# First layer as three products, and transfers that subtract the mean and add the residual, in a fused recurrent kernel

## The diff under test

U and V of a tile are formed from three products instead of two of full depth. With the feature chunks 0, 1, 6, 7 of the weights called the outer ones and 2 to 5 the inner ones: S is the outer weights times the sum of the two halves of x, snapped to SBUF by ScalarE; U adds to S, in the same PSUM bank, differences of weights times the inner chunks of x; Y is sums of weights times the outer chunks of x, and V = S - Y on VectorE. The weight sums and differences are formed once in the prologue. The mean subtraction of tiles 2 and up is done by a transfer that spreads the negative mean over the tile and one that adds x to it; the residual is added by a transfer into the output tile. The orders of the period on ScalarE and TensorE are new, `Gb` is gone (Silu works in place), and the load of the global net's first weight goes to another buffer.

```diff
             def normalise(k):
                 ...
+                else:
+                    dve.wait_ge(s_xc[k % 3], 16 * ((k - 2) // 3 + 1))
+                    dve.tensor_mul(out=ct(xn[k % 3]), in0=ct(xn[k % 3]),
+                                   in1=MR[:, TT:2 * TT].unsqueeze(1).broadcast_to([P, NCH, TT])).then_inc(s_xn, 1)
+            def pair_sum(k):
+                dve.wait_ge(s_cast, k + 1)
+                ...
+                x = xnb[k % 2]
+                dve.tensor_add(out=xsum[:], in0=x[:, 0:4, 2:TT + 2], in1=x[:, 4:8, 2:TT + 2]).then_inc(s_xs, 1)
+            def v_part(k, j):
+                b, before, _ = slot[("v", k, j)]
+                if k >= 1:
+                    dve.wait_ge(s_pre, 8 * (k - 1) + 4 + j + 1)
+                dve.wait_ge(s_snap, 4 * k + j + 1)
+                dve.wait_ge(s_full[b], before + 1)
+                dve.tensor_sub(out=Vs[:, 2 * j:2 * j + 2, :], in0=shared(k)[:, 2 * j:2 * j + 2, :],
+                               in1=pb[b][:].rearrange("p (c t) -> p c t", c=2)).then_inc(s_uv, 1)
             def finish(k):
                 dve.wait_ge(s_tg, k + 1)
                 dve.wait_ge(s_ev, 4 * k + 4)
-                dve.tensor_mul(out=Gb[:], in0=Gb[:], in1=sv_[k % 2][:]).then_inc(s_f2, 1)
-                dve.wait_ge(s_f2, k + 1)
-                dve.wait_ge(s_xr[k % 2], 16 * (k // 2 + 1))
-                dve.tensor_add(out=xr[k % 2][:], in0=Gb[:], in1=xr[k % 2][:]).then_inc(s_fin, 1)
+                if k >= 2:
+                    dve.wait_ge(s_out[k % 2], 16 * (k // 2))
+                dve.tensor_mul(out=xr[k % 2][:], in0=Zb[:], in1=sv_[k % 2][:]).then_inc(s_fin, 1)
             ...
-            dve.tensor_scalar(out=w1n[:], in0=w1b[:, 2:6, :], scalar1=-1.0, scalar2=None,
-                              op0=ALU.mult).then_inc(s_w1n, 1)
+            dve.tensor_add(out=wy[:], in0=w1b[:, 0:4, :], in1=w1b[:, 4:8, :]).then_inc(s_wy, 1)
+            dve.wait_ge(s_wy, 1)
+            dve.tensor_sub(out=w1b[:, 4:6, :], in0=w1b[:, 4:6, :], in1=w1b[:, 0:2, :])
+            dve.tensor_sub(out=w1b[:, 2:4, :], in0=w1b[:, 2:4, :], in1=w1b[:, 6:8, :]).then_inc(s_wx, 1)
             ...
+                if k + 1 < NT:
+                    pair_sum(k + 1)
                 cycle2(k)
                 if k + 1 < NT:
                     scan(k + 1)
+                    for j in range(4):
+                        v_part(k + 1, j)
                 if k + 2 < NT:
                     normalise(k + 2)

 # SyncE and GpSimd queues
+            def mean_spread(k):
+                sync.wait_ge(s_mr, 16 * (k - 1))
+                sync.dma_start(out=ct(xn[k % 3]), in_=MR[:, 0:TT].unsqueeze(1).broadcast_to([P, NCH, TT])
+                               ).then_inc(s_nm[k % 3], 16)
+            def add_x(k):
+                pool.wait_ge(s_nm[k % 3], 16 * ((k - 2) // 3 + 1))
+                pool.dma_start(out=xn[k % 3][:], in_=xt[k], accum_op=ALU.add).then_inc(s_xc[k % 3], 16)
+            def add_residual(k):
+                pool.wait_ge(s_fin, k + 1)
+                pool.dma_start(out=xr[k % 2][:], in_=xt[k], accum_op=ALU.add).then_inc(s_xa[k % 2], 16)
             ...
-                    x_load(k + 2)
-                    mr_load(k + 2)
+                    mean_spread(k + 2)
+                if k + 3 < NT:
+                    mr_load(k + 3)
             ...
-            for k in range(1, NT):
-                halo(k)
+            for k in range(NT):
+                if k + 2 < NT:
+                    add_x(k + 2)
+                if k + 1 < NT:
+                    halo(k + 1)
+                if k >= 1:
+                    add_residual(k - 1)

 # ScalarE, one period
+            def snap(k, j):
+                act.wait_ge(s_sh, 4 * k + j + 1)
+                ...
+                bank = pb[slot[("u", k, j)][0]]
+                act.activation(out=shared(k)[:, 2 * j:2 * j + 2, :], in_=bank[:].rearrange("p (c t) -> p c t", c=2),
+                               func=AF.Copy).then_inc(s_snap, 1)
+                for j in range(4):
+                    gelu_pre(k, 1, j)
                 if k >= 1:
                     evict(k, 0)
-                gelu_pre(k, 1, 1)
-                if k >= 1:
                     evict(k, 1)
-                gelu_pre(k, 1, 2)
-                gelu_pre(k, 1, 3)
-                if k >= 1 and k + 1 < NT:
-                    evict(k, 2)
-                    cast_x(k + 1)
+                    if k + 1 < NT:
+                        cast_x(k + 1)
                 gelu2(k, 1, 0)
                 gelu2(k, 1, 1)
                 gelu3(k, 1)
-                if k >= 1 and k + 1 < NT:
+                tanh_k(k, 1)
+                if k >= 1:
+                    evict(k, 2)
+                    tanh_out(k - 1)
                     evict(k, 3)
                 ...
-                for j in range(4):
-                    if k + 1 < NT:
-                        gelu_u(k + 1, j)
-                    gelu_pre(k, 2, j)
-                    if k + 1 < NT:
-                        keep_uv(k + 1, j)
-                if k + 1 < NT:
-                    cast_scan(k + 1)
-                    gelu2(k + 1, 0, 0)
-                    gelu2(k + 1, 0, 1)
-                gelu2(k, 2, 0)
-                gelu2(k, 2, 1)
-                if k + 1 < NT:
-                    gelu3(k + 1, 0)
-                gelu3(k, 2)
-                if k + 1 < NT:
-                    tanh_k(k + 1, 0)
-                tanh_k(k, 2)
+                if k + 1 < NT:
+                    for j in range(4):
+                        snap(k + 1, j)
+                    gelu_pre(k, 2, 0)
+                    gelu_u(k + 1, 0)
+                    keep_u(k + 1, 0)
+                    gelu_pre(k, 2, 1)
+                    for j in range(1, 4):
+                        gelu_u(k + 1, j)
+                    keep_u(k + 1, 1)
+                    gelu_pre(k, 2, 2)
+                    gelu_pre(k, 2, 3)
+                    gelu2(k + 1, 0, 0)
+                    keep_u(k + 1, 2)
+                    keep_u(k + 1, 3)
+                    gelu2(k + 1, 0, 1)
+                    cast_scan(k + 1)
+                    gelu3(k + 1, 0)
+                    gelu2(k, 2, 0)
+                    tanh_k(k + 1, 0)
+                ...
+                gelu2(k, 2, 1)
+                gelu3(k, 2)
+                tanh_k(k, 2)

 # TensorE
+            def y_net(k, j):
+                bank, full = empty(("v", k, j))
+                x = xnb[k % 2]
+                product(bank, j, [(wy[:, n, :], x[:, c, 2:TT + 2]) for n, c in enumerate((0, 1, 6, 7))]
+                        ).then_inc(full, 1)
+            def s_net(k, j):
+                bank, _ = empty(("u", k, j))
+                if j == 0:
+                    pe.wait_ge(s_xs, k + 1)
+                product(bank, j, [(w1b[:, c, :], xsum[:, n, :]) for n, c in enumerate((0, 1, 6, 7))],
+                        whole_bank=True).then_inc(s_sh, 1)
+            def u_net(k, j):
+                bank, full = pb[slot[("u", k, j)][0]], s_full[slot[("u", k, j)][0]]
+                pe.wait_ge(s_snap, 4 * k + j + 1)
+                product(bank, j, [(w1b[:, c, :], xnb[k % 2][:, c, 2:TT + 2]) for c in range(2, 6)],
+                        first=False, whole_bank=True).then_inc(full, 1)
             ...
-                cut = [0, 6, 7, 8] if k + 1 < NT else [0, 4, 4, 4]
+                cut = [0, 4, 5, 6] if k + 1 < NT else [0, 4, 4, 4]
             ...
                     for j in range(4):
+                        s_net(k + 1, j)
+                    for j in range(4):
                         u_net(k + 1, j)
-                        v_net(k + 1, j)
-                if k + 1 < NT:
+                    for j in range(4):
+                        y_net(k + 1, j)
                     layer2(k + 1, 0)
-                layer2(k, 2)
+                layer2_half(k, 2, 0)
                 if k + 1 < NT:
                     layer3(k + 1, 0)
-                layer3(k, 2)
+                layer2_half(k, 2, 1)
                 if k + 1 < NT:
                     layer4(k + 1, 0)
+                layer3(k, 2)
                 layer4(k, 2)
```

More of the change, by code:

```diff
@@ L104, in build_nc @@
             place(("l2", k + 1, 0, 0), 0)
-            place(("l2", k + 1, 0, 1), 1)
-        place(("l2", k, 2, 0), 2)
+            place(("l2", k + 1, 0, 1), 2)
+        place(("l2", k, 2, 0), 1)
         place(("l2", k, 2, 1), 3)
@@ L190, in bl, with by_tile, shared @@
             return t[:].rearrange("p (b f) -> p b f", b=2)
+        def by_tile(t):
+            return t[:].rearrange("p (t b) -> p t b", b=2)
+        def shared(k):
+            return pre[:].rearrange("p a b t -> p (a b) t") if k == 0 else ct(Ss)
         s_small = sem("s_small")
@@ L203, in build_nc @@
         s_scr = sem("s_scr")
-        s_xr = [sem(f"s_xr{i}") for i in range(2)]
+        s_nm = [sem(f"s_nm{i}") for i in range(3)]
+        s_xc = [sem(f"s_xc{i}") for i in range(3)]
+        s_xa = [sem(f"s_xa{i}") for i in range(2)]
+        s_xl = sem("s_xl")
```

(128 more changed lines are left out.)

86 lines of the change are left out of this document (40 added, 46 removed).

## The computation

```python
xn = (x - mean) / sqrt(var + eps)                       # over the 1024 features
s  = einsum('tbd,ed->tbe', scan(a*s + (1-a)*xn), W) + b # recurrence, projection
s  = s + depthwise_conv(xn, conv_w, 5 taps) + conv_b

def _coupling_net(h):                                   # 1024 -> 1024 -> 512 -> 256 -> 1
    h = _gelu(h @ w1 + b1)
    h = _gelu(h @ w2 + b2)
    h = _gelu(h @ w3 + b3)
    return sigmoid(h @ w4 + b4)

def _twist(x):
    o_r, o_i, p_r, p_i = split(x, 4, axis=-1)
    return concatenate([p_r, -p_i, -o_r, o_i], axis=-1)

gf, out = _global_net(xn.mean(axis=1)), xn
for _ in range(3):
    tf = _coupling_net(out)
    coupling = 0.1 + adaptive_range * (0.7 * gf + 0.3 * tf - 0.5) * 2.0
    out = out + coupling * _twist(out)
return x + s * silu(out)
```

## Baseline

| | |
|---|---|
| Time before, median of 3 runs | 787.66 us (786.47 to 851.74) |
| Profiled execution, own time | 787.82 us |
| Profiled execution, span of the slowest core | 786.2 us |
| Busy: TensorE matmul, VectorE, ScalarE | 682.7 (87%), 654.9 (83%), 545.7 (69%) us |
| Chain that ended last | TensorE 80%, DMA 8%, VectorE 5%, ScalarE 4% |
| Cores, first to last instruction | 777.5 to 786.2 us, granted clock 0.959 to 0.967 |

### Profiler output for the unedited kernel

How to read it: one execution, slowest core, us unless ns; L and a number is a source line. 1 busy time by engine, 2 the same in 40 slices (tenths; PEclk the granted TensorE clock), 3 DMA queues, 4 the chain that set the end, 5 groups by cost and what they waited for, 6 DMA issues and landing times.

```text
span 786.2 us, 16818 instructions; the slowest of 8 cores (777.5 to 786.2 us)
## 1 busy us (share of the span) xinstructions
PE 682.7 (87%) x6048; PEld 574.6 (73%) x6048; DVE 654.9 (83%) x941; ACT 545.7 (69%) x1084; POOL 44.5 (6%) x83
## 2 busy tenths in 40 slices
PE   0365587999999999999999999999999999999770
PEld 0243354888888888888888888888888888888640
DVE  1697662968989898989898989898989898998767
ACT  0135223678787878787878788887979796969561
POOL 5000000000101010101010101010101000010000
PEclk9997896999999999999999999999999999999985
DMA  8999943003131313131313130313122221320211
GB/s 145 316 274 238 318 138 114 1 2 121 56 121 55 122 54 122 55 122 54 122 55 121 43 116 40 114 43 118 59 108 68 83 93 60 117 108 3 107 54 54
DMA packets 13680, 80.84 MB, mean 103 GB/s; under 512 B 2080, under 2 KB 2080, under 8 KB 4640
## 3 DMA queue, kind: packets, MB, share of 16 engines
q1 hardware_dynamic: 12880, 75.06, 27.1%
q0 software_dynamic: 720, 4.72, 4.1%
HBM read 67.68 MB, written 16.81 MB: 107 GB/s over the span
## 4 chain that ended last, share of the span: by engine, by line
PE 80%; DMA 8%; DVE 5%; ACT 4%; issue 3%; SPq 0%; DVEq 0%; ACTq 0%
PE pb L898 22%; PE pb L928 14%; PE pb L874 14%; PE pb L886 13%; PE pb L931 9%; DMA xr<-x_n 6%; PE pb L908 6%; DVE bnst L577 2%; PE pb L916 2%; DMA Gb<-x_n 2%; ACT h L444 1%; ACT h L431 1%; PE pb L853 1%; ACT h L438 0%; ACT L401 0%
## 5 line engine op out<-in xcount | busy, mean ns | idle before, releaser
L898 PE MATMUL pb<-h,w2b 128*128 128x256 bf16 x1536 | 181.4, 279 | 8.6 <-ACT h L431 8.6
L898 PEld LDWEIGHTS pb<-h,w2b 128*128 128x128 bf16 x1536 | 152.6, 100 | 33.1 <-issue 12.8
L431 ACT ACTIVATE h<-pre,svec_s 128x256 bf16<-128x256 f32 x256 | 115.7, 522 | 42.5 <-DVE pre L682 41.1
L928 PE MATMUL pb<-svb,wtsb 128*128 128x256 bf16 x1024 | 134.9, 276 | 1.9 <-issue 1.1
L874 PE MATMUL pb<-xnb,w1b 128*128 128x256 bf16 x1024 | 125.4, 275 | 0.0
L928 PEld LDWEIGHTS pb<-svb,wtsb 128*128 128x128 bf16 x1024 | 99.8, 99 | 18.1 <-issue 5.8
L874 PEld LDWEIGHTS pb<-xnb,w1b 128*128 128x128 bf16 x1024 | 100.0, 98 | 15.9 <-issue 1.2
L438 ACT ACTIVATE h<-pb,svec_s 128x256 bf16<-128x256 f32 x192 | 78.6, 472 | 34.4 <-PE pb L898 32.4
L931 PE MATMUL pb<-xnb,diag 128*128 128x256 bf16 x640 | 91.7, 274 | 0.0
L886 PE MATMUL pb<-xnb,w1b 128*128 128x256 bf16 x512 | 87.3, 272 | 0.0
L634 DVE TENSOR_TENSOR_SCAN scanb<-a_s,carry,xn 128x256 f32<-128x256 f32 x128 | 83.8, 723 | 0.1
(11 more groups left out here) (116 smaller groups left out, 923.7 us busy)
## 6 DMA issues: line engine op xcount, KB each, us to landing
xn<-x_t SPq DMA_DIRECT2D x16, 1024.0 KB, 4.9
xr<-x_t SPq DMA_DIRECT2D x16, 1024.0 KB, 8.4
y_t<-xr SPq DMA_DIRECT2D x15, 1024.0 KB, 3.8
xr<-x_n SPq DMA_DIRECT2D x7, 1024.0 KB, 21.5
sret<-w_ret_t SPq DMA_DIRECT2D x4, 1024.0 KB, 33.7
MR<-scr_stats SPq DMA_DIRECT2D x14, 256.0 KB, 6.3
Zb<-x_n SPq DMA_DIRECT2D x3, 1024.0 KB, 18.1
Gb<-x_n SPq DMA_DIRECT2D x3, 1024.0 KB, 12.8
```

The source lines that it names most:

```text
L431: act.activation(out=h1[0][:, 2 * j + m, :], in_=pre[:, n % 4, m, :], func=AF.Gelu, bias=svec[:, SV_B1 + 2 * j + m:SV_B1 + 2 * j + m + 1]) ...
L898: i = pe.matmul(out=bank[:, m * TT:(m + 1) * TT], lhsT=w2b[:, cc, e * P:(e + 1) * P], rhs=h1[c == 0][:, cc, :], start=(cc == 0), stop=(cc ...
L928: pe.matmul(out=o, lhsT=wtsb[:, c, e * P:(e + 1) * P], rhs=svb[:, c, :], start=(c == 0), stop=False)
```

## Timing with the edit

Change in run time: -1.1%.

The kernel after the change takes 778.47 us (median of 4 runs, 777.55 to 779.88) beside 787.36 us for the kernel before (4 runs). The ratio is 0.9888, with a 95% interval of 0.987 to 0.9906: 1.1% faster. One run of the kernel before (851.74 us) and one of the first experiment's kernel (807.86 us) fell into the chip's slower state, and ratios and intervals leave them out. The span of the profiled core went from 786.2 to 776.9 us.

What follows compares the result with a forecast made beforehand. TensorE was taken to bound the kernel: a 40.59 us period less 3.6 us of matmuls gives 37.0, plus 1 to 2 us of waits 38.6; 15 periods save 30 us, the start unchanged. Predicted 757 us, range 741 to 775.

Steps and rivals of the forecast that it cites:

- a tile period of 38.6 us: Steady part: TensorE's 37.0 us plus waits, instead of 40.59 us; over 15 periods 30 us saved.
- The three products: Two 64-matmul products of a tile become three of 32 on TensorE: 32 fewer matmuls at 112.7 ns, 3.6 us.
- 1 to 2 us of waits: Added to the period because chains through ScalarE are less covered, four attention blocks instead of six ahead of layer 2.
- TensorE floor of 37.0 us: The period that TensorE alone would allow after losing 3.6 us of matmuls from 40.59 us.
- the back-to-back layers: Layers 3 and 4 of the third cycle, ending the period behind their Gelus; named among reasons for 1 to 2 us waits.
- The step that failed first: Steady part: matmuls priced at 112.7 ns each, from a window at granted clock 1.00; 32 removed save 3.6 us.
- The step that failed second: Prologue: the start, bound by transfers, stays about as it is.
- a fifteenth period: The saving was counted over 15 periods, each going from 40.59 to 38.6 us, 30 us in all.
- The rival of the forecast: Mean broadcast and accumulating load take 22 us against some 18: periods about 42 us, kernel 808 us; slower had chance 0.09.
- The estimate for the pair sum: VectorE, each tile: a pair sum over half of 2,048 columns, put at 1.1 us.

Runs made afterwards that it cites:

- the first experiment's kernel: Kernel after the change with the next tile's first two projection blocks moved into TensorE's two waits at the period's end; 741.14 us, ratio 0.941 to the kernel before.

## Review

### Why the prediction was wrong

The forecast was 757 us, from a tile period of 38.6 us instead of 40.59 and a prologue that stays as it is. 778.47 us were measured, outside the range of 741 to 775; the move of 1.1% is about three tenths of the one forecast. In the trace 14 periods gave 18.3 us where 28 were forecast, and the prologue took 8.4 us of it back.

**The main cause: waits that the new order leaves open on TensorE, and the lower clock that follows them.** The new order ends each period with layer 3 and layer 4 of the third cycle, each right behind a Gelu that it needs. TensorE waits 1.11 and 0.72 us there. Mostly in every second period the granted clock then falls, to 0.63 over the next 4 us. With two projection blocks of the next tile moved into the two waits, and everything else kept, all periods but the first ran at clock 1.00 and took 36.9 us instead of 39.4 us on average, and the kernel took 741.14 us instead of 778.47, 5.9% less than the kernel before. Over 14 periods the two waits are 14 x 1.83 = 26 us and the falls some 13 us more; filling the waits gave back 33.7 us of these 39 (552.0 to 518.3 us), as a wait of 0.42 us in layer 2 stayed in each period. Two waits of 0.72 us at the end of the period, put into the kernel before, which has none of the new transfers, brought falls too, to 0.60 over 4 us (one run). On each of the eight cores the clock fell 6 to 8 times in 14 periods after the change, at most once with the waits filled, not at all in the kernel before, and 2 to 5 times with two waits put into it.

**The three products did what was forecast.** 32 fewer matmuls in a tile were to be worth 3.6 us of period. With the waits filled, the period fell from 40.59 to 36.88 us, 3.7 us, and the two kernels have about the same idle time on TensorE in a period (0.39 to 0.55 us before the change, 0.42 to 0.90 us with the waits filled).

**The waits were sized rightly.** The forecast put 1 to 2 us of waits on a TensorE floor of 37.0 us, since fewer blocks would cover the chains through ScalarE, and named the back-to-back layers as the place. The waits are 1.83 us, and a period without a fall is 38.5 us, where 38.6 was forecast.

**The step that failed first: every matmul was priced at the clock of 1.00 that the kernel before had in its steady part.** That kernel had no wait longer than 0.4 us in a period. The forecast added up to 2 us of idle time and left the price of a matmul as it was. A fall costs about 1.6 us (40.1 against 38.5 us), and 8 of 14 periods were of the long kind: 552.0 us less 14 x 38.5 is 13 us. Of these, 1.2 us are the first period's, whose fall comes behind another wait, of 2.04 us for VectorE, and such a fall is there with the two waits filled, too. The Trainium skill, page "TensorE: Matmul & The Clock Gate", section "HAM oscillation — how this bites in real kernels", describes matmul stretches that start at the lower clock after each wait for a transfer. The trace agrees in kind, with 1.67 us against 1.03 us for 8 matmuls after the waits; but the gaps that the section speaks of are longer than the 1.11 and 0.72 us here, and here the same waits are followed by a fall in some periods and by none in others. The measurement decides, and why only some periods have a fall is open.

**The step that failed second: the start, bound by transfers, was taken to stay about as it is.** The first cycle 1 started 9.1 us later on the profiled cores, and 11.2 us later by the medians of the eight cores (118.7 and 129.9 us). Two things that the change does there were taken out one at a time. With the load of the global net's first weight cut to an eighth, cycle 1 started 5.5 us earlier (5.2 by the medians); with the new weight sums on VectorE left out, 1.7 us earlier (3.1 by the medians). Some 2 to 3 us are left, if the two add up, which was not run. How the load costs this much is in part argued. The change moves it from 65.38 us, where the transfers now have a lull (a busy share of 0.63 from 70 to 80 us, where it was 1.01), to 103.00 us, 0.30 us ahead of the last block of rows, on which the global net and so the first cycle depend. But that block was already issued 5.4 us late when the moved load began, and cutting the load takes bytes out of the prologue besides. What made the block's issue late, apart from the sums, is open.

By these terms the forecast closes. To 757 us come 8.4 us up to the scan of tile 1; 9.6 us for the 14 periods, which gave 18.3 us where 27.9 were forecast; and 2.6 us at the end, which took 0.6 us more where a fifteenth period was to save 2.0. Together that is 777.6 us, beside 778.47 measured.

**The rival of the forecast did not come about.** The spread of the means and the accumulating load were to be too slow for some 18 us of room. They land after 4.9 and 8.1 us, and VectorE doesn't wait for them.

**The estimate for the pair sum was too high.** It was put at 1.1 us, from half the columns of a 2.29 us row; it took 0.68 us, on bf16. The Trainium skill, page "VectorE: DVE Perf Modes", section "The perf-mode tier table (the rule you actually need)", gives a sum of two bf16 tensors twice the rate of fp32; the trace agrees, with 2.29 us for 4,096 bf16 columns where 2,048 fp32 columns take 2.29 us. The sum is followed by a wait of 3.20 us on VectorE, so the difference of 0.4 us doesn't set the period.

### What to carry to other kernels

When a change shortens the engine that sets the period, look in the new order for places where that engine waits for another's last result, and put independent work of the next tile there: here two blocks of 13 matmuls were worth about 37 us of 778. A short wait on TensorE costs its own length and may cost the clock of the next stretch, so the granted clock by small windows belongs beside the busy share. A load that is moved within a prologue bound by transfers has to be priced by what it runs beside at its new place and by the lull that it leaves at the old one.

### What the runs showed of the hardware that was not expected

- Two waits of about 0.7 us, 1.6 us apart, were followed by a granted clock of 0.60 over 4 us in one period, and by 1.00 in the next period. In a kernel without such waits, with 0.39 us at most, the clock stayed at 1.00 in these 14 periods on all eight cores.
- A transfer that adds 1 MB from HBM to a tile in SBUF landed after 8.1 to 8.3 us (medians), and a spread of 1 KB rows to 1 MB within SBUF after 4.9 us, as fast as one of the plain loads of 1 MB before (4.9 us; the other took 8.4).
- With a converting load of 2 MB of fp32 issued 0.30 us ahead of it, a plain load of 1 MB was used 13.8 us after its issue; with an eighth of that load, issued 2.9 us behind it, at most 8.9 us after.
- A VectorE difference with one operand in PSUM took no longer than operations of the same 512 columns within SBUF: four in a row took 2.48 us, or 0.62 us each, where two within SBUF in a row took 1.29 us.
